# Token attention by heads: row tiles for the scores, column tiles for the values, two token tiles per vector operation

**Trace summary.** How to read it: one execution, slowest core, us unless ns; L and a number is a source line. 1 busy time by engine, 2 the same in 40 slices (tenths; PEclk the granted TensorE clock), 3 DMA queues, 4 the chain that set the end, 5 groups by cost and what they waited for, 6 DMA issues and landing times. The chain is left out here.

```text
span 1396.9 us, 16940 instructions
## 1 busy us (share of the span) xinstructions
PE 1260.3 (90%) x5528; PEld 883.3 (63%) x5528; DVE 927.6 (66%) x1623; ACT 425.8 (30%) x1107; POOL 503.8 (36%) x451
## 2 busy tenths in 40 slices
PE   5995789889999999999999999759999799788986
PEld 4852486467777777777777777546788455344443
DVE  5249775477677767777767777645555588565885
ACT  4132302113323233232332323336231344203443
POOL 3212554454443434444344342103111024443550
PEclk9998998999999999999999999979999999987998
DMA  5000013010100101010100100032000300000001
GB/s 220 0 0 0 1 36 139 23 46 31 33 29 31 30 30 31 29 38 23 38 30 23 38 23 1 0 147 97 0 0 1 124 1 1 0 0 0 1 1 60
DMA packets 21207, 47.36 MB, mean 34 GB/s; under 512 B 3937, under 2 KB 4706, under 8 KB 19618
## 3 DMA queue, kind: packets, MB, share of 16 engines
q1 hardware_dynamic: 21154, 46.69, 9.8%
HBM read 44.59 MB, written 2.10 MB: 33 GB/s over the span
## 5 line engine op out<-in xcount | busy, mean ns | idle before, releaser
L779 POOL TENSOR_TENSOR a_qT<-a_turned 128x512 f32<-128x512 f32 x64 | 81.5, 1273 | 271.2 <-DVE a_turned L998 271.2
L937 ACT ACTIVATE a_prob<-ps,a_bias 128x128 f32<-128x128 f32 x256 | 90.4, 365 | 174.8 <-DVE a_bias L1027 174.8
L39 PE MATMUL ps<-a_wo,a_oT 128*128 (+1 forms) x256 | 112.6, 440 | 10.7 <-DVE a_oT L51 10.7
L1020 DVE COPY_PREDICATED ps<-a_hidden,a_fill 128x512 f32<-128x512 int32 x64 | 71.7, 1120 | 66.1 <-issue 65.5
L39 PE MATMUL ps<-a_xT,a_wq 128*128 128x512 f32 x256 | 112.1, 438 | 0.2 <-DVE a_xT L51 0.2
L41 PE MATMUL ps<-a_wo,a_oT 128*128 (+1 forms) x256 | 102.3, 400 | 0.0
L41 PE MATMUL ps<-a_xT,a_wq 128*128 128x512 f32 x256 | 101.7, 397 | 0.0
L40 PE MATMUL ps<-a_xT,a_wq 128*128 128x512 f32 x256 | 101.7, 397 | 0.0
L40 PE MATMUL ps<-a_wo,a_oT 128*128 (+1 forms) x256 | 101.3, 396 | 0.0
L879 PEld LDWEIGHTS ps<-a_kT,a_qT 128*128 128x128 f32 x512 | 66.5, 193 | 41.4 <-issue 38.7
L121 POOL TENSOR_SCALAR varpe<-meanvar 128x1 f32<-128x1 f32 x64 | 28.8, 450 | 163.9 <-DVE meanvar L116 163.9
(11 more groups left out here) (308 smaller groups left out, 3069.6 us busy)
## 6 DMA issues: line engine op xcount, KB each, us to landing
a_piece<-in_a_wq SPq DMA_DIRECT2D x32, 256.0 KB, 2.6
a_piece<-in_a_wo SPq DMA_DIRECT2D x32, 256.0 KB, 3.0
f_whole<-in_f_w SPq DMA_DIRECT2D x6, 1024.0 KB, 5.4
ctxT<-in_ctxT SPq DMA_DIRECT2D x2, 1024.0 KB, 7.8
x<-in_x SPq DMA_DIRECT2D x8, 256.0 KB, 11.4
f_w<-in_f_w SPq DMA_DIRECT2D x2, 1024.0 KB, 7.5
a_wk<-in_a_wk SPq DMA_DIRECT2D x8, 256.0 KB, 2.7
a_wv<-in_a_wv SPq DMA_DIRECT2D x1, 2048.0 KB, 12.9
```

Of the source, the lines that this page charges most:

```text
L39: nc.tensor.matmul(out, weights[HI], moving[HI], start=first, stop=False)
L779: nc.gpsimd.tensor_tensor(dst, turned[:, slot, 0, :], turned[:, slot, 1, :], ALU.add)\
L937: nc.scalar.activation(prob[:, slot, h, :], ps[:, S_BANK, h * P:(h + 1) * P], ACT.Exp, bias=bias[:, slot, h:h + 1], scale=scale, accum_out ...
L1020: nc.vector.copy_predicated(scores, hidden[:, b, :].unsqueeze(1).to_broadcast([P, R, P]), fill[:, :].unsqueeze(1).to_broadcast([P, R, P])) ...
```

**Timings so far.**

| what | value |
|---|---|
| median of 3 runs | 1400.41 us (1397.17 to 1402.02) |
| profiled execution, span | 1396.9 us |
| TensorE busy over the span | 1260.3 us, 90% |
| VectorE busy | 927.6 us, 66% |
| ScalarE busy | 425.8 us, 30% |
| GpSimd busy | 503.8 us, 36% |
| granted TensorE clock, 40 slices | 0.7 to 0.9 of full (0.9 stands for 0.9 or more) |

**Reference program.**

```python
def _L3_xattn_ref(query, key, value, Wq, bq, Wk, bk, Wv, bv, proj_k, proj_v, Wm, bm):
    B, D, N, H, K = (4, 128, 512, 16, 32)
    HD = D // H
    def _conv1x1(x, W, b):
        return jnp.einsum('od,bdn->bon', W, x) + b[None, :, None]
    b = query.shape[0]
    q = _conv1x1(query, Wq, bq)
    k = _conv1x1(key, Wk, bk)
    v = _conv1x1(value, Wv, bv)
    k = jnp.einsum('bdn,nk->bdk', k, proj_k)
    v = jnp.einsum('bdn,nk->bdk', v, proj_v)
    q = q.reshape(b, HD, H, -1)
    k = k.reshape(b, HD, H, -1)
    v = v.reshape(b, HD, H, -1)
    scores = jnp.einsum('bdhn,bdhk->bhnk', q, k) / HD ** 0.5
    prob = jax.nn.softmax(scores, axis=-1)
    x = jnp.einsum('bhnk,bdhk->bdhn', prob, v)
    return _conv1x1(x.reshape(b, HD * H, -1), Wm, bm)
```

**Patch.** Channels of q, of the keys and of the values are put in the order of their heads (h, d) instead of (d, h): five copies by GpSimd reorder the weights Wq, Wk, Wv and the biases bk, bv in an earlier block, and the loads of Wm, bq and the mask permute rows. With that order the first 64 rows of q hold heads 0 to 7. The scores of a tile of 128 tokens become two products of 64 rows by 256 columns, into two banks, each in its own half of the rows of the array. The value product becomes four products into 32 output channels each, which don't accumulate. Reductions, subtraction, reciprocal, exponential and division take two token tiles in one instruction. The product with Wq and that with Wm now share one bank, and the order of the calls on TensorE and ScalarE is changed. The number of transposes and of copies out of them stays as it is.

```diff
--- before.py
+++ after.py
@@ -1464,6 +1464,8 @@
                       .then_inc(S["sums_ready"], 1)
                 if b >= 2:
                     k.row_rstd(pool, link, 5, b - 2)
+                if b == 2:
+                    order_by_heads(k, pool, a3)
...
-        "w": k.sb(ctx, "a3_w", [P, 4, P]),
+        "w": k.sb(ctx, "a3_w", [P, 3, P]), "wm": k.sb(ctx, "a3_wm", [P, P]),
+        "w_heads": k.sb(ctx, "a3_w_heads", [P, 3, P]),
         "proj": k.sb(ctx, "a3_proj", [P, C, NK + P]),
-        "bcol": k.sb(ctx, "a3_bcol", [P, 2]),
-        "brow": k.sb(ctx, "a3_brow", [1, 2, P]),
+        "bq": k.sb(ctx, "a3_bq", [P, 2]), "bm": k.sb(ctx, "a3_bm", [P, 2]),
+        "brow": k.sb(ctx, "a3_brow", [1, 2, P]), "brow_heads": k.sb(ctx, "a3_brow_heads", [1, 2, P]),
         "ones": k.sb(ctx, "a3_ones", [P, 1]),
-        "of_head": k.sb(ctx, "a3_of_head", [P, H]),
-        "of_pair": k.sb(ctx, "a3_of_pair", [P, J, P])}
+        "of_head": k.sb(ctx, "a3_of_head", [P, H]), "of_row": k.sb(ctx, "a3_of_row", [P, H // 2]),
+        "of_key": k.sb(ctx, "a3_of_key", [P, HG]),
+        "by_heads": k.sem("a3_by_heads")}
...
+    def channels_by_head(ap):
+        return ap.rearrange("(d h) n -> h d n", h=16)
+
+    k.load(sp, "a3_consts", a["proj"][:, :, :], dram["a3_proj"])
+    k.load(sp, "a3_consts", a["ones"][:, :], dram["a3_ones"])
+    k.load(sp, "a3_consts", a["w"][:, :, :], dram["a3_w"][:, 0:3, :])
+    k.load(sp, "a3_consts", a["wm"][:, :], channels_by_head(dram["a3_w"][:, 3, :]))
+    k.load(sp, "a3_consts", a["brow"][:, :, :], dram["a3_brow"])
+    k.load(sp, "a3_consts", a["bq"][:, :], channels_by_head(dram["a3_bcol"]))
+    k.load(sp, "a3_consts", a["bm"][:, :], dram["a3_bcol"])
+    k.load(sp, "a3_consts", a["of_head"][:, :], channels_by_head(dram["a3_of_head"]))
+    k.load(sp, "a3_consts", a["of_key"][:, :], dram["a3_of_pair"][:, 0, 0:4])
+
+
+def order_by_heads(k, pool, a):
+
+    k.arrived(pool, "a3_consts")
+    for n in range(3):
+        k.nc.gpsimd.tensor_copy(a["w_heads"][:, n, :].rearrange("p (h d) -> p h d", h=16),
+                                a["w"][:, n, :].rearrange("p (d h) -> p h d", h=16)).then_inc(a["by_heads"], 1)
+    for n in range(2):
+        k.nc.gpsimd.tensor_copy(a["brow_heads"][:, n, :].rearrange("p (h d) -> p h d", h=16),
+                                a["brow"][:, n, :].rearrange("p (d h) -> p h d", h=16)).then_inc(a["by_heads"], 1)
...
+    HG = P // NK
+    J = H // HG
+    R, HR = 2, H // 2
+    W = 2 * P
+    HALVES = D // W
     scale = 1.0 / float((P // H) ** 0.5)
     PROJ = NK + P
-    Q_BANK, S_BANK, T_BANK, PV_BANK, OUT_BANK = 0, 1, 3, 5, 6
+    T_BANK, PV_BANK, X_BANK = 4, 6, 7
+    PAIRS = NB * HALVES
+    WEIGHTS, BIASES = 3, 5
...
-        spread_v = k.sb(ctx, "a3_spread_v", [P, 2, J, P])
+        spread_k = k.sb(ctx, "a3_spread_k", [P, 2, HR, NK])
+        spread_v = k.sb(ctx, "a3_spread_v", [P, 2, P])
         q = k.sb(ctx, "a3_q", [P, 2, D])
-        top = k.sb(ctx, "a3_top", [P, 2, H])
-        prob = k.sb(ctx, "a3_prob", [P, 3, H, NK])
-        total = k.sb(ctx, "a3_total", [P, 2, H])
-        inv = k.sb(ctx, "a3_inv", [P, 2, H])
+        top = k.sb(ctx, "a3_top", [P, 2, 2 * H])
+        prob = k.sb(ctx, "a3_prob", [P, 3, R, 2, HR * NK])
+        total = k.sb(ctx, "a3_total", [P, 2, 2 * H])
+        inv = k.sb(ctx, "a3_inv", [P, 2, 2 * H])
...
+                    pool.wait_ge(S["row_masked"], 1)
                     pool.wait_ge(a["made_copied"], KEYS)
-                    k.arrived(pool, "a3_consts")
-                after_first(pool, S["s_ready"], T * (b - 1))
-                nc.gpsimd.tensor_tensor(spread_k[:, b % 2, :, :], keys[:, b, :].unsqueeze(1).to_broadcast([P, H, NK]),
-                                        of_head[:, :].unsqueeze(2).to_broadcast([P, H, NK]), ALU.mult)\
+                after_first(pool, S["s_ready"], HALVES * (b - 1))
+                nc.gpsimd.tensor_tensor(spread_k[:, b % 2, :, :], keys[:, b, :].unsqueeze(1).to_broadcast([P, HR, NK]),
+                                        of_row[:, :].unsqueeze(2).to_broadcast([P, HR, NK]), ALU.mult)\
                   .then_inc(S["k_spread"], 1)
                 if b == 0:
                     pool.wait_ge(a["made_copied"], VALUES + 1)
                     k.arrived(pool, "a3_consts")
                 after_first(pool, S["o_ready"], b - 1)
-                nc.gpsimd.tensor_tensor(spread_v[:, b % 2, :, :], values[:, b, :].unsqueeze(1).to_broadcast([P, J, P]),
-                                        of_pair[:, :, :], ALU.mult).then_inc(S["v_spread"], 1)
+                each = [P, J, HG, P // H]
+                nc.gpsimd.tensor_tensor(spread_v[:, b % 2, :].rearrange("p (j i d) -> p j i d", j=J, i=HG),
+                                        values[:, b, :].rearrange("p (j i d) -> p j i d", j=J, i=HG),
+                                        of_key[:, :].unsqueeze(1).unsqueeze(3).to_broadcast(each), ALU.mult)\
+                  .then_inc(S["v_spread"], 1)
 
             spread(0)
-            for u in range(TILES):
-                b, t = u // T, u % T
-                pool.wait_ge(S["inv_ready"], u + 1)
-                nc.gpsimd.tensor_tensor(prob[:, u % 3, :, :], prob[:, u % 3, :, :],
-                                        inv[:, u % 2, :].unsqueeze(2).to_broadcast([P, H, NK]), ALU.mult)\
+            for v in range(PAIRS):
+                b, s = v // HALVES, v % HALVES
+                pool.wait_ge(S["inv_ready"], v + 1)
+                p = prob[:, v % 3, :, :, :].rearrange("p r i k -> p (r i k)").rearrange("p (g k) -> p g k", k=NK)
+                nc.gpsimd.tensor_tensor(p, p, inv[:, v % 2, :].unsqueeze(2).to_broadcast([P, 2 * H, NK]), ALU.mult)\
                     .then_inc(S["prob_ready"], 1)
-                if t == 1 and b + 1 < NB:
+                if s == 0 and b + 1 < NB:
                     spread(b + 1)
-                if t == 2 and b >= 2:
-                    k.row_rstd(pool, link, 7, b - 2)
-            k.row_rstd(pool, link, 7, NB - 2)
-            k.row_rstd(pool, link, 7, NB - 1)
+                if s == 0 and b >= 3:
+                    k.row_rstd(pool, link, 7, b - 3)
+            for b in range(NB - 3, NB):
+                k.row_rstd(pool, link, 7, b)
             k.pool_count = link.n
 
         @block.tensor
         def _(pe):
             mm = nc.tensor.matmul
-            k.arrived(pe, "a3_consts")
-            k.arrived(pe, "a3_consts")
+
             def query(b):
                 if b == 0:
-                    k.arrived(pe, "a3_consts")
+                    pe.wait_ge(a["by_heads"], WEIGHTS)
                 pe.wait_ge(k.xn_ready, NB * 6 + b + 1)
-                after_first(pe, S["q_copied"], b)
-                mm(ps[:, Q_BANK, :], w[:, 0, :], k.xn[:, b % 2, :], start=True, stop=True).then_inc(S["q_ready"], 1)
+                if b < 4:
+                    after_first(pe, S["q_copied"], b)
+                else:
+                    pe.wait_ge(S["added"], b - 3)
+                mm(ps[:, X_BANK, :], w[:, 0, :], k.xn[:, b % 2, :], start=True, stop=True).then_inc(S["q_ready"], 1)
 
             query(0)
-            k.arrived(pe, "a3_consts")
+            pe.wait_ge(a["by_heads"], BIASES)
             pe.wait_ge(a["made_copied"], PROJECTED)
             mm(ps[:, PV_BANK, 0:NB * NK], w[:, 1, :], ck[:, :, :].rearrange("p b k -> p (b k)"), start=True, stop=False)
             mm(ps[:, PV_BANK, 0:NB * NK], brow[:, 0, :], sums_k[:, :, :].rearrange("p b k -> p (b k)"),
                start=False, stop=True).then_inc(a["made"], 1)
             for half in range(2):
                 for b in range(4 * half, 4 * half + 4):
-                    out = ps[:, OUT_BANK + half, (b % 4) * P:(b % 4 + 1) * P]
+                    out = ps[:, T_BANK + half, (b % 4) * P:(b % 4 + 1) * P]
                     mm(out, cv[:, b, :], w[:, 2, :], start=True, stop=False)
                     last = mm(out, sums[:, NK:PROJ], brow[:, 1, :], start=False, stop=True)
                 last.then_inc(a["made"], 1)
-
             pe.wait_ge(a["made_copied"], KEYS)
             pe.wait_ge(a["made_copied"], VALUES + 1)
 
-            def scores(u):
-                b, t = u // T, u % T
-                if t == 0:
+            def scores(v):
+
+                b, s = v // HALVES, v % HALVES
+                if s == 0:
                     pe.wait_ge(S["q_copied"], b + 1)
                     pe.wait_ge(S["k_spread"], b + 1)
-                after_first(pe, S["shifted"], u - 1)
-                mm(ps[:, S_BANK + u % 2, :], q[:, b % 2, t * P:(t + 1) * P],
-                   spread_k[:, b % 2, :, :].rearrange("p h k -> p (h k)"), start=True, stop=True)\
-                    .then_inc(S["s_ready"], 1)
-
-            def transposes(u):
-                pe.wait_ge(S["prob_ready"], u + 1)
-                after_first(pe, S["pt_copied"], u - 1)
-                k.transpose4(T_BANK + u % 2, prob[:, u % 3, :, :].rearrange("p h k -> p (h k)"))\
-                    .then_inc(S["pt_ready"], 1)
```

(211 more changed lines are left out.)

**Forecast.** Token attention was taken as bound by VectorE plus its waits for in-order TensorE. Saving 2.2 us in each of seven periods, about 16 us, less 2 us given back, led to 1386 us, range 1377 to 1397.

**After the run.** Slower: a run takes 1.1% more time than it did.

The changed kernel takes 1414.16 us (median of 4 runs, 1412.49 to 1420.16), the kernel before 1401.22 us beside it. The ratio is 1.0108 with a 95% interval of 1.0084 to 1.0132: slower by 13 us. The prediction was 1386 us with a range of 1377 to 1397.

The account below looks back on a forecast made before the run.

Parts of the forecast that it names:

- VectorE sets the end of this stage: Token attention: VectorE, plus its waits for in-order TensorE, bounds the stage; 9.4 us of VectorE work, period near 9.9 us.
- an operation over two tiles saves its fixed cost: VectorE in token attention: 0.13 us saved on each of three operations, 0.15 on the reciprocal; 0.5 a pair, 1.0 a block.
- the reciprocal of 16 elements: VectorE in token attention: its 253 ns taken as nearly all fixed cost, so 0.15 us saved by pairing.
- the small tiles run at the same time: TensorE in token attention: score work falls from 36.2 to about 18 us, value work from 28.9 to about 7.
- TensorE's need of 6 us a block: TensorE in token attention: 11.04 us a block less 2.3 and 2.7 leaves 6 us.
- seven periods would each save 2.2 us: Steady part of token attention: 2.2 us saved in each of seven periods, about 16 us.
- The fill by pairs: Token attention: a longer fill by pairs, given back; 2 us together with TensorE at half clock now and then.
- with its waits almost gone: VectorE in token attention: its waits nearly vanish, so 9.4 us of work gives a period near 9.9 us.
- the clock, put at a part of 2 us: TensorE at half clock now and then after a thin stretch; with the longer fill, 2 us given back together.
- The strongest way to the other side: Token attention: small tiles run in turn, shape changes drain the array, TensorE needs over 12.2 us a block; about 1408 us.
- the longer steps stretch the handshakes: Second half of the slower case in token attention: longer steps stretch the handshakes; about 1408 us with the first half.

**Why the prediction was wrong.**

The main cause of the 13 us lost: GpSimd spreads the keys of the next block behind the division of the current block's first pair, too late for the scores that need them. TensorE idles 4.97 us for it in a block, and its clock falls to half behind the gap. With nothing but this spreading put ahead of the division, the changed kernel took 1377.16 us instead of 1414.16.

That VectorE sets the end of this stage: right as a bound. With the keys spread early the changed kernel takes 9.70 us a block with VectorE busy 9.49 of it, where 9.4 and a period of 9.9 were forecast. In the changed kernel as it stands a block takes 15.3 us in the mean, and VectorE idles over a third of it.

That an operation over two tiles saves its fixed cost, about 1.0 us a block: right, though less of it shows in the busy time. VectorE's busy time in a block fell from 10.38 us to 9.75, and to 9.49 with the keys spread early, which is 0.6 to 0.9 us. By the mean lengths of the four operations, of which neighbours overlap a little in the trace, it is 0.56 us a pair or 1.1 us a block, as forecast. One reason given was misread: the reciprocal of 16 elements was called nearly all fixed cost, but with 32 elements it takes 353 ns where it took 253, so some 0.1 us of the 0.25 grow with the elements.

That the small tiles run at the same time: right. At full clock the four score products of 256 columns for two token tiles take 1.13 us together, while one product of 512 columns, for one token tile, takes 1.02 us and four value products in a row took 3.60; as four column tiles they take 1.07. This is what the Trainium skill says in "TensorEngine Tiling (Array Packing)", "Key Properties": different tiles can load weights and multiply in parallel. The trace agrees, by those numbers. TensorE's need of 6 us a block was put too low: it is 7.5 us busy in a block of 9.70, which still leaves it room.

That seven periods would each save 2.2 us, 16 us in all: with the keys spread early five steps between sums into x saved 2.5 to 2.9 us each, and the last two, which end the stage, together 9.4 us. The fill by pairs was sized well: from the first reduction to the first sum into x it took 25.67 us with the keys early and 23.52 before.

The step that failed is "with its waits almost gone". I summed the work of TensorE and VectorE and took for granted that the handshakes would follow. VectorE's wait for scores, without the long one ahead of the stage's first reduction, was 11.1 us before and did not vanish but became 34.0 us. The change kept the spreading of the next block's keys behind the division of a unit of the current block, but the unit had grown from one of four tiles to one of two pairs. Before, the keys were spread behind the second of four tiles at 1322.91 to 1323.95 us, and TensorE came to them at 1324.62, still with 0.67 us to spare, as it had the long value products to do first:

```profile
1321.19 3.60 PE L1932 MATMUL ps<-a_probT,a_spread_v 128*128 128x512 f32 x8
...
1322.91 1.04 POOL L1858 TENSOR_TENSOR a_spread_k<-a_keys,a_of_head 128x512 f32<-128x512 f32 x1
...
1324.62 1.02 PE L1917 MATMUL ps<-a_spread_k,a_q 128*128 128x512 f32 x2
```

Afterwards the division of the first pair waits for VectorE in the second pair, which is when the scores of the next block are due. That is a cycle within the block: scores, reduction and subtraction of the second pair, sum and reciprocal of the first, its division for 2.06 us, the keys for 0.61, and only then new scores. TensorE idled 4.97 us and VectorE 2.96 us in it.

Putting that one call ahead of the division took 37.0 us off the changed kernel. The other side shows it too: the kernel before, with its keys and values spread one tile later, went from 1401.83 to 1412.51 us, and its scores started 0.09 us behind the spread keys.

The second step that was mis-sized is the clock, put at a part of 2 us. In a block the idle 4.97 us brought the granted clock down to 0.50 (1.2 GHz) for the work that follows, the mean over the four middle blocks to 0.78, and the work behind the gap had to be done before VectorE could go on. With the gap filled by products whose results nobody uses, and the late keys kept, the clock was 1.00 and the kernel took 1404.1 us, so the clock is about 10 us of the 37 between the changed kernel and the one with the keys spread early. The Trainium skill, in "TensorE: Matmul & The Clock Gate", "What's actually happening", says that the throttled state is the default and activity releases it. The trace agrees: 0.50 behind the idle stretch, 1.00 with the same wait once it was filled.

The strongest way to the other side was named as small tiles running one after another and draining the array, to 1408 us. The time came out on that side, but by another mechanism. Its second half, "the longer steps stretch the handshakes", was nearly it; what I failed to do was to follow one block through GpSimd's list, where a division and the keys for the next block stand behind each other.

**What to carry to other kernels.**

When the unit of a pipeline doubles, take every call that prepares the next round and ask how many units ahead it stood, and behind whose result in its own engine's list: "behind the second of four" is not "behind the first of two". Work that depends on nothing recent belongs ahead of a wait, even on an engine that is mostly idle. An unexplained "issue" gap on one engine is worth holding against the ends of all others' work; here another engine's tile had been finished 0.10 us before. A gap on TensorE is paid twice when it brings the clock down.

**What the runs showed of the hardware.**

Going from whole-array products to the row tiles costs about 0.2 us. In the changed kernel with its keys spread ahead of the division, a product of 512 columns at 1313.68 us was followed by the first row-tiled one 1.06 us later, while in the kernel before such a product was followed by the next whole-array one after 0.86 us:

```profile
1325.92 1.02 PE L1939 MATMUL ps<-a_o,a_w 128*128 128x512 f32 x2
...
1326.78 1.02 PE L1917 MATMUL ps<-a_spread_k,a_q 128*128 128x512 f32 x2
```

Going back costs about as much. Without a change between them, two sets of row-tiled scores took 2.00 us where one took 1.13, so they stood 0.87 us apart (in the kernel with the keys early and the scores ahead of the product with Wq). With the keys early alone, the transposes followed the row-tiled scores after 1.06 us (1309.81 to 1310.87), and the next whole-array product followed the column-tiled value products after 0.99 us (1312.69 to 1313.68). The Trainium skill says in "TensorEngine Tiling (Array Packing)", "Key Properties", that changing the tiling mode drains TensorE. The 0.1 to 0.2 us agree with it in kind. The trace has the first weight load of the new shape start with its product and not under the work before, which is about as long (0.19 us). With six such changes in a block this makes about 1 us of TensorE's 7.5, an estimate from these gaps, off the path here.

GpSimd's five copies that reorder weights and biases took 2.0 us (1147.66 to 1149.63), some 100 us ahead of the stage, and the stage's first reduction came at 1268.30 us where it had come at 1267.88.
